# Attention stage: the first half of the transposed scores issued ahead of the next projection, and its exponent ahead of the projection's high part

## The chip, the core and the metric

The kernel runs on one core of one Trainium2 chip. The metric is device time in microseconds (us), from the start of the launch to its end. A core has a matrix engine (TensorE, in the profile PE, with its weight loads shown apart as PEld), a vector engine (VectorE, DVE), an activation engine (ScalarE, ACT), GpSimd (POOL) and a queue engine (SyncE, SP). Each runs its own instruction list in order; they meet only through semaphores. DMAs are issued from SP's list and, for one kind, from ACT's list (shown as ACTq).

## The reference, cut to what matters

The program is a two-layer block: cross attention, a mixture-of-experts feed-forward, an autocorrelation layer and a ternary feed-forward. Only the first, the cross attention, is touched:

```python
x = x + jnp.tanh(g_xattn[0]) * _L0_xattn_ref(_layernorm(x), ctx, ctx, mask, Wq, bq, Wk, bk, Wv, bv, Wo, bo)

q = _split_heads(Q @ Wq.T + bq)          # 128 batches, 16 heads of 16
k = _split_heads(K @ Wk.T + bk)
v = _split_heads(V @ Wv.T + bv)
scores = jnp.einsum('bhqd,bhkd->bhqk', q, k) / np.sqrt(D_HEAD)
scores = jnp.where(mask == 0, -1e9, scores)
attn = jax.nn.softmax(scores, axis=-1)
ctx = jnp.einsum('bhqk,bhkd->bhqd', attn, v)
return ctx @ Wo.T + bo
```

There are 128 batches of 128 rows by 256 columns.

## The kernel before, in words

`cross_attention` is a software pipeline written by hand. The generator `slots` yields one slot after another; in slot s each engine does its share for several batches at different ages. Four slots make one loop body. The order of every engine's list is the order of the calls in its block; there is no scheduler.

In slot s, PE does, in this order: the second half of the transposed scores of batch s-1 (`scores_turned`, L545), `turn_max` for batch s (L643), the transposes of the normalised rows and the context of batch s+6 (`turn_inputs`, L571 and L573), the values of batch s+2 (L558), the first half of the scores of batch s+1 (L531), the weighted sums of batch s-1 (`weigh`, L588 and L592), the second half of the scores (L531), the transpose of the output rows of batch s-2 (`turn_t`, L603), one projection (`project`, L615: queries and keys take turns, each time for two batches), the first half of the transposed scores of batch s (L545), the router's product (L623) and the output projection (L632, L634).

ACT evacuates and activates. Between two slots' worth of PE work it does: `t_out` (L716, after L603), `project_high` (L735, two activations that read the projection's PSUM bank `qk` and write its bf16 high part to `stg`), `exponents(s, 0)` (L687, the exponent of the first half of the transposed scores, out of the bank pair `st` into `pT`), `write_first` (L727, a DMA issued from ACT's own list, which waits until L735 is done), `normalise_in` for batch s+7 (L710, writes `xhat`), `max_out` (L680, for the next slot's batch), `exponents` of the second half (L687), `inputs_high` (L702), `v_out` (L695) and `normalise_out` (L723).

The joints between them that matter here:

- `st` is a single buffer: the next transposed scores wait until the exponent has read it (`exps`).
- `qk` and `stg` are single buffers too: the next projection waits for `sl` (VectorE's low part, L828, which itself waits for `sh`, the high part).
- `turn_inputs` of a slot waits for `xhs`, the `xhat` that ACT's L710 wrote at the end of the slot before.
- `turn_max` waits for `nlo`, which POOL's L505 and L508 make from VectorE's second maximum (L786).
- The staged projections go to DRAM by three DMAs (L727 from ACT, L405 and L408 from SP) and come back as stacks in another layout (four DMAs at L428, every second slot) for the scores of a batch two slots later (`stl`).
- `scores_turned(s, 0)` waits for `negd`: the maxima of batch s, which SP's two DMAs at L440 write into the stacks (`place_max`, after L680).

Of the kernel before, what the change touches and what calls it, by code (L numbers as in the profile page):

```python
# [48 lines left out]
def first(b, k):  # L49

    return isinstance(b, int) and b < k
# [109 lines left out]
def slots(eng, n):  # L161


    for s in range(-AHEAD_ROW, 4):
        yield s, s % 4, s // 4
    with eng.Fori(1, n // 4 - 3) as j:
        for r in range(4):
            yield 4 * j + r, r, j
    for s in range(n - 12, n + 2):
        yield s, s % 4, s // 4  # L170


def inside(b, n):

    return not isinstance(b, int) or 0 <= b < n
# [15 lines left out]
def cross_attention(nc, ctx, K):  # L191
# [11 lines left out]
    n = K.n  # L203
# [173 lines left out]
    def row(b):  # L377
        return K.xres[:, bass.ds(b * D, D)]
# [4 lines left out]
    def projection(s, r, j):  # L383

        which = (r + 1) % 2
        return which, Batch(r, j, 5 - which)
# [3 lines left out]
    def image(which, at, i):  # L390

        return K.stacked[which, bass.ds(at.pair, 1), :, i * DH:(i + 1) * DH, :].rearrange(
            "o t d (b x) -> (o d b) t x", x=2 * PT)
# [4 lines left out]
    with nc.Block() as block:  # L398
# [121 lines left out]
        def _(pe):  # L520
# [14 lines left out]
            def scores_turned(at, u):  # L535
                if u == 0:
                    pe.wait_ge(negd[at.half], 16 * NEGS * (at.pair + 1))
                if not first(at.b, 1) or u:
                    pe.wait_ge(exps, 2 * at.b + u)
                for i in range(NB // 2):  # L540
                    for tt in range(2):
                        rows = slice(64 * tt, 64 * tt + ROWS + 3)
                        cols = slice(at.half * P, (at.half + 1) * P)
                        blk = u * (NB // 2) + i
                        mm = pe.matmul(stbank[:, tt * 512 + i * P:tt * 512 + (i + 1) * P], kst[rows, at.buf, blk, cols],  # L545
                                       qst[rows, at.buf, blk, cols], start=True, stop=True)
                mm.then_inc(stmm, 1)
# [48 lines left out]
            def turn_t(s, b):  # L596
                pe.wait_ge(ts, b + 1)
                if inside(s + AHEAD_TURN, n):
                    pe.wait_ge(xlo, s + AHEAD_TURN + 1)
                else:  # L600
                    pe.wait_ge(lgs, b)
                for c in range(DC):
                    mm = pe.transpose(fbank[:, c * P:(c + 1) * P], t[:, c * P:(c + 1) * P], K.ident[:, :])  # L603
                mm.then_inc(ttm, 1)
# [41 lines left out]
            for s, r, j in slots(pe, n):  # L646
                which, at = projection(s, r, j)
                if inside(s - 1, n):
                    scores_turned(Batch(r, j, -1), 1)
                if inside(s, n):  # L650
                    turn_max(s)
                if inside(s + AHEAD_TURN, n):
                    turn_inputs(s, Batch(r, j, AHEAD_TURN))
                if inside(s + AHEAD_V, n):
                    project_v(s, r, Batch(r, j, AHEAD_V))
                if inside(s + 1, n):
                    scores(Batch(r, j, 1), 0)
                if inside(s - 1, n):
                    weigh(s, Batch(r, j, -1), 0, (r - 1) % 4)
                    weigh(s, Batch(r, j, -1), 1, (r - 1) % 4)  # L660
                if inside(s + 1, n):
                    scores(Batch(r, j, 1), 1)
                if inside(s - 2, n):
                    turn_t(s, s - 2)
                if inside(at.b, n):
                    project(s, which, at)
                if inside(s, n):
                    scores_turned(Batch(r, j, 0), 0)
                if inside(s - 2, n):
                    route(s - 2)  # L670
                if inside(s - 1, n):
                    out_project(s, s - 1)

        @block.scalar
        def _(act):
            def max_out(at):
                act.wait_ge(ngm, at.b + 1)
                if not first(at.b, 1):
                    act.wait_ge(negd[1 - at.half], 16 * NEGS * (at.pair if at.half == 0 else at.pair + 1))
                act.activation(nm[:, :], pvbank[0:2 * H, 0:P], ACT.Copy).then_inc(nms, 1)  # L680

            def exponents(b, u):
                act.wait_ge(stmm, 2 * b + u + 1)
                if not first(b, 1):
                    act.wait_ge(pvs, 2 * b + u - 1)
                act.sem_inc(K.passed, 1)
                act.activation(pT[:, u].rearrange("p t i k -> p (t i k)"), stbank[:, :], ACT.Exp,  # L687
                               bias=maddT[:, bass.ds(b, 1)]).then_inc(exps, 1)

            def v_out(at, buf):  # L690
                act.wait_ge(vmm, at.b + 1)
                if not first(at.b, 4):
                    act.wait_ge(pvs, 2 * at.b - 6)
                to = vz[:, buf].rearrange("p (b t) e -> p b (t e)", t=2).rearrange("p b (x d) -> p b x d", d=DH)
                act.activation(to[:, :, 0:4:3, :], obank[:, 0:D].rearrange("p (b t d) -> p b t d", t=2, d=DH), ACT.Copy  # L695
                               ).then_inc(vzs, 1)

            def inputs_high(at):
                act.wait_ge(tin, at.b + 1)
                if not first(at.b, 4):  # L700
                    act.wait_ge(vmm, at.b - 3)
                act.activation(xT[:, at.buf, :, 0, :, at.half * P:(at.half + 1) * P],  # L702
                               fbank[:, :].rearrange("p (s c k) -> p s c k", s=2, c=DC), ACT.Copy).then_inc(xhi, 1)

            def normalise_in(b):
                act.wait_ge(sh1s, b + 1)
                if not first(b, 1):
                    act.wait_ge(tin, b)
                act.sem_inc(K.passed, 1)
                act.activation(xhat[:, :], row(b), ACT.Identity, bias=sh1[:, 0:1], scale=rs1[:, 0:1]).then_inc(xhs, 1)  # L710

            def t_out(b):
                act.wait_ge(ttm, b + 1)
                if not first(b, 1):
                    act.wait_ge(lgm, b)
                act.activation(tT[:, :], fbank[:, 0:D], ACT.Copy).then_inc(tts, 1)  # L716

            def normalise_out(b):
                act.wait_ge(sh2s, b + 1)
                if not first(b, 1):  # L720
                    act.wait_ge(ttm, b)
                act.sem_inc(K.passed, 1)
                act.activation(t[:, :], row(b), ACT.Identity, bias=sh2[:, 0:1], scale=rs2[:, 0:1]).then_inc(ts, 1)  # L723

            def write_first(s, which, at):
                act.wait_ge(sh, s + 6)
                act.dma_start(image(which, at, 0), staged(0)).then_inc(wrote_first, 16)  # L727

            def project_high(s, which):
                act.wait_ge(pj, s + 6)  # L730
                if not first(s + 5, 1):
                    act.wait_ge(wrote_first, 16 * (s + 5))
                    act.wait_ge(wrote_second, 16 * (s + 5))
                for m in range(DC):
                    cp = act.activation(stg[:, 0, m, :], qkbank[:, m * PT:(m + 1) * PT], ACT.Identity,  # L735
                                        bias=bias[:, which, m:m + 1])
                cp.then_inc(sh, 1)

            for s, r, j in slots(act, n):
                which, at = projection(s, r, j)  # L740
                if inside(s, n):
                    max_out(Batch(r, j, 0))
                if inside(s - 1, n):
                    exponents(s - 1, 1)
                if inside(s + AHEAD_TURN, n):
                    inputs_high(Batch(r, j, AHEAD_TURN))
                if inside(s + AHEAD_V, n):
                    v_out(Batch(r, j, AHEAD_V), (r + AHEAD_V) % 4)
                if inside(s - 2, n):
                    normalise_out(s - 2)  # L750
                    t_out(s - 2)
                if inside(at.b, n):
                    project_high(s, which)
                if inside(s, n):
                    exponents(s, 0)
                if inside(at.b, n):
                    write_first(s, which, at)
                if inside(s + AHEAD_STATS, n):
                    normalise_in(s + AHEAD_STATS)
# [1584 lines left out]
```

## Time and profile before

| | us |
|---|---|
| median of 3 runs | 3376.48 (3372.85 to 3376.53) |
| profiled execution, its own time | 3377.03 |
| profiled execution, span of the trace | 3375.4 |
| attention's steady stretch, 100 to 1100 us: number of slots | 119 |
| PE busy over the span | 2957.9 (88%) |
| VectorE busy over the span | 2268.5 (67%) |
| ScalarE busy over the span | 1762.4 (52%) |

The table's first three rows differ by 1.6 us at most between the profiled time and its span, so what is read from the trace can be set against the runs nearly as it stands. The attention stage is the first part of the span, up to about 1180 us; from the page's slices, PE is there busy in nine tenths of the time or more. A busy share says nothing yet of which wait ends last; for that the timeline is read slot by slot.

### The profile page before, as it was taken

What the parts mean: (1) busy time and instruction counts of PE and PEld (TensorE: products, weight loads), DVE (VectorE), ACT (ScalarE), POOL (GpSimd) and SP (SyncE); (2) the same over time, 40 slices, a digit from 0 to 9 for tenths busy, and PEclk for the clock granted to TensorE, in tenths of its full rate; (3) what the DMA queues carried; (4) which work ended last, traced back from release to release, by engine and by line L of the source; (5) the groups of instructions that cost most, each with busy time, mean ns of one, the idle gap of its engine ahead of it and who ended that gap; (6) DMA issues with size and microseconds to landing.
All of it is one profiled execution on the core that took longest, in us unless ns stands there. A gap on an engine that the chain in (4) does not pass through costs nothing. (4 is left out here: it accounts for less than half of the span.)

```text
span 3375.4 us, 93347 instructions
## 1 busy us (share of the span) xinstructions
PE 2957.9 (88%) x29326; PEld 2104.2 (62%) x29326; DVE 2268.5 (67%) x4966; ACT 1762.4 (52%) x3413; POOL 1089.5 (32%) x2118
## 2 busy tenths in 40 slices
PE   3999999999999610599999999987997979999998
PEld 2777777777777410366666666656885865555554
DVE  3888888888888687222222222226885768999997
ACT  1666666666666345222222222224553338888886
POOL 3233333333333167310111001006774902333333
PEclk8999999999999855799999999998998999999999
DMA  3555555555555132322222221113442652232332
GB/s 96 143 146 146 146 146 146 146 146 146 146 148 149 39 123 97 105 63 56 71 76 76 51 76 53 49 45 99 123 122 80 164 137 79 86 92 88 86 88 63
DMA packets 429024, 348.79 MB, mean 103 GB/s; under 512 B 197459, under 2 KB 404310, under 8 KB 428886
## 3 DMA queue, kind: packets, MB, share of 16 engines
q1 hardware_dynamic: 356342, 244.19, 28.2%
q10 hardware_dynamic: 56448, 54.54, 4.8%
q0 software_dynamic: 16096, 48.25, 4.5%
q8 instruction: 83, 1.36, 0.2%
q14 instruction: 55, 0.45, 0.0%
HBM read 164.73 MB, written 142.77 MB: 91 GB/s over the span
## 5 line engine op out<-in xcount | busy, mean ns | idle before, releaser
L1274 PE MATMUL d_hb<-d_tT,d_w 128*128 128x512 bf16 x1920 | 464.0, 381 | 140.8 <-DMA d_tT<-parts 108.7
L1332 DVE SCALAR_TENSOR_TENSOR d_hT<-d_hb,d_hT 128x512 bf16<-128x512 f32 x320 | 220.9, 692 | 538.1 <-ACT d_hT L1312 538.1
L1312 ACT ACTIVATE d_hT<-d_hb 128x512 bf16<-128x512 f32 x320 | 190.8, 597 | 544.4 <-PE d_hb L1274 543.6
L1286 PE MATMUL d_yb<-d_w,d_hT 128*128 128x256 bf16 x3840 | 458.4, 273 | 0.0
L1286 PEld LDWEIGHTS d_yb<-d_w,d_hT 128*128 128x128 bf16 x3840 | 375.8, 98 | 94.7
L1274 PEld LDWEIGHTS d_hb<-d_tT,d_w 128*128 128x128 bf16 x1920 | 185.2, 98 | 330.0 <-issue 121.2
L786 DVE TENSOR_REDUCE a_negm<-a_s 128x8 f32<-128x1024 f32 x256 | 312.2, 1219 | 97.2 <-PE a_s L531 96.9
L687 ACT ACTIVATE a_pT<-a_st,a_maddT 128x1024 f32<-128x1024 f32 x256 | 285.1, 1114 | 2.8 <-PE a_st L545 1.6
L1948 PE MATMUL h_bank<-h_xT,h_wf 128*128 128x512 bf16 x1024 | 265.3, 382 | 15.8 <-DMA h_xT<-parts 15.8
L1960 PE MATMUL h_bank<-h_wp,h_hT 128*128 128x256 bf16 x2048 | 265.1, 273 | 0.7 <-DVE h_hT L2169 0.7
L1960 PEld LDWEIGHTS h_bank<-h_wp,h_hT 128*128 128x128 bf16 x2048 | 200.3, 98 | 78.1 <-DVE h_hT L2169 1.0
L814 DVE RECIPROCAL a_coT<-a_pv 128x256 f32<-128x256 f32 x128 | 225.0, 1758 | 17.8 <-PE a_pv L592 7.1
L2169 DVE SCALAR_TENSOR_TENSOR h_hT<-h_hf,h_lnw,h_hT 128x512 bf16<-128x512 f32 x256 | 205.4, 812 | 46.7 <-ACT h_hT L2033 46.7
L1470 POOL DMA_INDIRECT e_eo<-eout,e_at x128 | 129.4, 1011 | 263.0 <-DVE e_at L1567 229.3
L1254 POOL CAST d_w<-d_staging 128x2048 bf16<-128x2048 f32 x14 | 26.4, 1884 | 577.6 <-PE d_yb L1286 533.6
L2033 ACT ACTIVATE h_hT<-h_hf,h_lnw 128x512 bf16<-128x512 f32 x256 | 184.8, 722 | 15.7 <-PE h_bank L1960 1.6
L2084 POOL TENSOR_TENSOR h_osb<-h_osb,h_gu 128x256 f32<-128x256 f32 x128 | 116.9, 933 | 215.7 <-DVE h_osb L2203 215.7
L735 ACT ACTIVATE a_stg<-a_qk,a_bias 128x256 bf16<-128x256 f32 x256 | 107.5, 471 | 150.3 <-PE a_qk L615 150.3
L1948 PEld LDWEIGHTS h_bank<-h_xT,h_wf 128*128 128x128 bf16 x1024 | 95.7, 101 | 135.5 <-issue 47.7
L588 PE MATMUL a_pv<-a_pT,a_vz 128*32 128x128 f32 x4096 | 162.3, 276 | 0.8 <-ACT a_nm L680 0.4
L2029 ACT ACTIVATE h_hf<-h_bank 128x512 f32<-128x512 f32 x256 | 149.5, 584 | 21.2 <-PE h_bank L1948 20.2
L592 PE MATMUL a_pv<-a_pT,a_onesz 128*32 128x128 f32 x4096 | 158.9, 273 | 0.0
(293 smaller groups left out, 6275.2 us busy)
## 6 DMA issues: line engine op xcount, KB each, us to landing
stacked<-a_stg SPq DMA_DIRECT2D x256, 128.0 KB
a_qst<-stacked SPq DMA_DIRECT2D x128, 192.0 KB
a_kst<-stacked SPq DMA_DIRECT2D x128, 192.0 KB
parts<-a_zeros SPq DMA_DIRECT2D x128, 160.0 KB
eout<-d_ys ACTq DMA_DIRECT2D x40, 512.0 KB
xres<-x SPq DMA_DIRECT2D x128, 128.0 KB, 2.1
a_cin<-ctx SPq DMA_DIRECT2D x128, 128.0 KB, 2.8
stacked<-a_stg ACTq DMA_DIRECT2D x128, 128.0 KB
```

The costliest lines, as they stand in the source:

```text
L588: pe.matmul(pvbank[32 * i:32 * i + 32, u * P:(u + 1) * P], vz[:, buf, h, :], pT[:, u, tt, i, :], start=tt == 0, stop=tt == 1)
L687: act.activation(pT[:, u].rearrange("p t i k -> p (t i k)"), stbank[:, :], ACT.Exp, bias=maddT[:, bass.ds(b, 1)]).then_inc(exps, 1)
L786: dve.tensor_reduce(negm[:, :, u * half:(u + 1) * half], sbank[:, :].rearrange("p (t i k) -> p t i k", t=2, i=half), AX.X, ALU.max, negate ...
L814: dve.reciprocal(coT[:, :], pvbank[:, D:2 * D]).then_inc(rds, 1)
L1274: mm = pe.matmul(bank[:, 0:G], w1[:, ep, wp, c * FF + f * P:c * FF + (f + 1) * P], tT[:, p, tp, c, :], start=k == 0, stop=k == 5)
L1286: mm = pe.matmul(yb[s][:, 0:D], hT[:, f % RING, hp, s * P:(s + 1) * P], w2[:, ep, wp, f * D:(f + 1) * D], start=f == 0 and hp == 0 and wp ...
L1312: act.activation(hT[:, f % RING, 0, :], hb[f % 2][:, 0:G], ACT.Relu).then_inc(hh, 1)
L1332: dve.scalar_tensor_tensor(hT[:, f % RING, 1, :], hb[f % 2][:, 0:G], 0.0, hT[:, f % RING, 0, :], ALU.max, ALU.subtract).then_inc(hl, 1)
L1948: mm = pe.matmul(hb[f % 2][:, :], wf[:, c, f * P:(f + 1) * P], xT[:, p, part, c, :], start=k == 0, stop=k == 3)
L1960: mm = pe.matmul(y_of(p, s), hT[:, f % RH, part, s * P:(s + 1) * P], wp[:, f, :], start=f == 0 and part == 0 and s % 2 == 0, stop=f == FC ...
L2033: act.activation(hT[:, f % RH, 0, :], hf[:, f, :], ACT.Copy, scale=lnw[:, f:f + 1]).then_inc(hh, 1)
L2169: dve.scalar_tensor_tensor(hT[:, f % RH, 1, :], hf[:, f, :], lnw[:, f:f + 1], hT[:, f % RH, 0, :], ALU.mult, ALU.subtract).then_inc(hl, 1)
```

## The change

Two calls are moved, one in PE's list and one in ACT's. In PE's list `scores_turned(s, 0)` now stands ahead of `project`, directly behind `turn_t`. In ACT's list `exponents(s, 0)` now stands ahead of `project_high`; `write_first` follows `project_high` directly. No instruction is added or taken away apart from one register operation on PE, and no shape, buffer or DMA is changed.

```diff
--- before.py
+++ after.py
@@ -662,10 +662,10 @@
                     scores(Batch(r, j, 1), 1)
                 if inside(s - 2, n):
                     turn_t(s, s - 2)
+                if inside(s, n):
+                    scores_turned(Batch(r, j, 0), 0)
                 if inside(at.b, n):
                     project(s, which, at)
-                if inside(s, n):
-                    scores_turned(Batch(r, j, 0), 0)
                 if inside(s - 2, n):
                     route(s - 2)
                 if inside(s - 1, n):
@@ -749,11 +749,10 @@
                 if inside(s - 2, n):
                     normalise_out(s - 2)
                     t_out(s - 2)
-                if inside(at.b, n):
-                    project_high(s, which)
                 if inside(s, n):
                     exponents(s, 0)
                 if inside(at.b, n):
+                    project_high(s, which)
                     write_first(s, which, at)
                 if inside(s + AHEAD_STATS, n):
                     normalise_in(s + AHEAD_STATS)
```

Here is PE's list in the loop, from the second half of the scores (L531) to the start of the next slot's transposes (L571), before the change. `a_st` is the bank pair of the transposed scores, `a_qk` that of the projection, `a_f` that of the transposes.

```order
L531 MATMUL a_s<-a_kst,a_qst 128x128 x8
L603 MATMUL a_f<-ident,a_t 128x128 x2
L615 MATMUL a_qk<-a_xT,a_wqT 128x256 x12
L545 MATMUL a_st<-a_qst,a_kst 128x128 x8
L623 MATMUL a_f<-a_wr,a_tT 128x8 x2
L632 MATMUL a_o<-a_brow,a_ones 128x256
L634 MATMUL a_o<-a_woT,a_coT 128x256 x2
L545 MATMUL a_st<-a_qst,a_kst 128x128 x8
L643 MATMUL a_pv<-a_identb,a_parts 32x128
L564 REGISTER_ALU
L565 ISA
L571 MATMUL a_f<-ident,a_xhat 128x128 x2
```

The same place after the change:

```order
L531 MATMUL a_s<-a_kst,a_qst 128x128 x8
L603 MATMUL a_f<-ident,a_t 128x128 x2
L545 MATMUL a_st<-a_qst,a_kst 128x128 x8
L615 MATMUL a_qk<-a_xT,a_wqT 128x256 x12
L623 MATMUL a_f<-a_wr,a_tT 128x8 x2
L632 MATMUL a_o<-a_brow,a_ones 128x256
L634 MATMUL a_o<-a_woT,a_coT 128x256 x2
L545 MATMUL a_st<-a_qst,a_kst 128x128 x8
L643 MATMUL a_pv<-a_identb,a_parts 32x128
L564 REGISTER_ALU
L565 ISA
L571 MATMUL a_f<-ident,a_xhat 128x128 x2
```

The eight matmuls of the first L545 have changed places with the twelve of L615; everything else on PE keeps its order.

This is ACT's list in the loop from behind `t_out` (L716) to the activation that writes `xhat` (L710), before the change; the names in brackets are the semaphores waited for (`a_proj_mm`: projection done on PE, `a_scoreT_mm`: transposed scores done, `a_proj_high`: L735 done).

```order
L732 REGISTER_ALU [waits a_proj_mm]
L735 ACTIVATE a_stg<-a_qk,a_bias 128x256 [waits a_high_written_again,a_high_written]
L735 ACTIVATE a_stg<-a_qk,a_bias 128x256
L683 ISA
L685 REGISTER_ALU [waits a_scoreT_mm]
L687 ISA [waits a_pv_mm]
L687 ACTIVATE a_pT<-a_st,a_maddT 128x1024
L727 ISA [waits a_proj_high]
L727 DMA stacked<-a_stg 64x2x512
L706 REGISTER_ALU
L710 ISA [waits a_shift1,a_in_mm]
L710 ACTIVATE a_xhat<-xres,a_sh,a_rs 128x256
```

The same place after the change:

```order
L683 ISA
L685 REGISTER_ALU [waits a_scoreT_mm]
L687 ISA [waits a_pv_mm]
L687 ACTIVATE a_pT<-a_st,a_maddT 128x1024
L732 REGISTER_ALU [waits a_proj_mm]
L735 ACTIVATE a_stg<-a_qk,a_bias 128x256 [waits a_high_written_again,a_high_written]
L735 ACTIVATE a_stg<-a_qk,a_bias 128x256
L727 ISA [waits a_proj_high]
L727 DMA stacked<-a_stg 64x2x512
L706 REGISTER_ALU
L710 ISA [waits a_shift1,a_in_mm]
L710 ACTIVATE a_xhat<-xres,a_sh,a_rs 128x256
```

The exponent (L687) has moved from between the two L735 and the DMA issue (L727) to ahead of the L735; the DMA issue and the activation that writes `xhat` follow the L735 directly.

## Rows read from the trace of the kernel before

**Rows 1.** Busy time by stretch; last line the sum of four stretches, 100 to 1100.
```profile
core 0: us, PE busy (x) PEld busy (x) DVE busy (x) ACT busy (x) POOL busy (x), PEclk, DMA share, GB/s
...
sum 1000.00, PE 973.71 PEld 748.35 DVE 880.23 ACT 670.49 POOL 317.90; mean PE 243.43 PEld 187.09 DVE 220.06 ACT 167.62 POOL 79.47
```

**Rows 2.** Waits, 100 to 1100 us: engine, line, releaser, total, times, longest.
```profile
ACT a_stg L735 <- PE a_qk L615: 126.3, 119, 1.1
...
PEld a_st L545 <- ACT a_pT L687: 40.1, 119, 0.3
...
PE a_f L571 <- ACT a_xhat L710: 14.2, 55, 0.3
```

**Rows 3.** Timeline of one slot: start, duration, engine, line, operation, tiles, idle before.
```profile
612.28 0.20 PEld L571 LDWEIGHTS a_f<-ident,a_xhat 128*128 128x128 f32 x2 [0.19 <-ACT a_xhat L710]
...
613.97 1.23 DVE L786 TENSOR_REDUCE a_negm<-a_s 128x8 f32<-128x1024 f32 x1 [0.58 <-PE a_s L531]
...
616.24 1.30 PEld L615 LDWEIGHTS a_qk<-a_xT,a_wqT 128*128 128x128 bf16 x12
...
616.54 0.38 ACT L716 ACTIVATE a_tT<-a_f 128x256 f32<-128x256 f32 x1 [0.83 <-PE a_f L603]
...
617.75 0.22 PEld L545 LDWEIGHTS a_st<-a_qst,a_kst 51*128 51x128 bf16 x8 [0.21 <-issue]
...
618.00 0.84 ACT L735 ACTIVATE a_stg<-a_qk,a_bias 128x256 bf16<-128x256 f32 x2 [1.07 <-PE a_qk L615]
618.01 1.22 DVE L786 TENSOR_REDUCE a_negm<-a_s 128x8 f32<-128x1024 f32 x1
618.07 0.52 PEld L623 LDWEIGHTS a_f<-a_wr,a_tT 128*128 128x128 f32 x4
...
618.73 1.11 ACT L687 ACTIVATE a_pT<-a_st,a_maddT 128x1024 f32<-128x1024 f32 x1
...
619.00 0.56 ACTq L727 DMA_DIRECT2D stacked<-a_stg  x1
...
619.22 0.87 DVE L828 SCALAR_TENSOR_TENSOR a_stg<-a_qk,a_bias,a_stg 128x256 bf16<-128x256 f32 x2
...
619.86 0.60 ACT L710 ACTIVATE a_xhat<-xres,a_sh,a_rs 128x256 f32 x1
619.89 0.23 PEld L545 LDWEIGHTS a_st<-a_qst,a_kst 51*128 51x128 bf16 x8 [0.34 <-ACT a_pT L687]
...
620.22 0.09 PEld L643 LDWEIGHTS a_pv<-a_identb,a_parts 128*32 128x32 bf16 x1
...
620.69 0.20 PEld L571 LDWEIGHTS a_f<-ident,a_xhat 128*128 128x128 f32 x2 [0.38 <-issue]
```

**Rows 4.** Timeline: the same loads at L571 in the neighbouring slots.
```profile
604.06 0.20 PEld L571 LDWEIGHTS a_f<-ident,a_xhat 128*128 128x128 f32 x2 [0.36 <-issue]
...
628.97 0.20 PEld L571 LDWEIGHTS a_f<-ident,a_xhat 128*128 128x128 f32 x2 [0.24 <-ACT a_xhat L710]
...
637.65 0.20 PEld L571 LDWEIGHTS a_f<-ident,a_xhat 128*128 128x128 f32 x2 [0.36 <-issue]
```

**Rows 5.** Timeline: the DMA issue and L710 one slot later.
```profile
627.45 0.58 ACTq L727 DMA_DIRECT2D stacked<-a_stg  x1
...
628.32 0.60 ACT L710 ACTIVATE a_xhat<-xres,a_sh,a_rs 128x256 f32 x1
```

**Rows 6.** Timeline: first scores (L531) in two slots, and SP's DMAs at L440.
```profile
613.52 0.22 PEld L531 LDWEIGHTS a_s<-a_kst,a_qst 49*128 49x128 bf16 x8 [0.21 <-issue]
...
630.50 0.23 PEld L531 LDWEIGHTS a_s<-a_kst,a_qst 49*128 49x128 bf16 x8 [0.49 <-issue]
630.51 0.40 PE L531 MATMUL a_s<-a_kst,a_qst 49*128 49x128 bf16 x8 [0.22 <-DMA a_kst<-stacked]
...
630.69 1.48 SPq L440 DMA_DIRECT2D a_qst<-a_nm  x2
```

**Rows 7.** DMA issues of the page: KB each, median us to landing.
```profile
xres<-x SPq DMA_DIRECT2D x128, 128.0 KB, 2.1
```

## The prediction

> **What bounds the kernel now.** I read the busy times by stretch first. In the steady part of the attention stage PE is busy 973.71 of 1000 us, VectorE 880.23, ScalarE 670.49, at a granted clock of 1.00 [rows 1]: PE looks like the bound, and 26 us of gaps like all there is to win. The list of waits names who keeps PE: its weight loads at L545, the second half of the transposed scores, wait 119 times, 40.1 us in all, for the exponent L687, and L571 waits for `xhat` of ACT's L710 [rows 2]. 119 slots in 1000 us are 8.40 us a slot. That list also shows ACT idle 126.3 us ahead of L735, for the projection on PE. The change seems made from these two lines.
>
> A total says how long a wait is, not whether the slot's length hangs on it. So I follow one slot in the timeline [rows 3]. PE starts L571 at 612.28 and the projection L615 at 616.24: 3.96, matmuls with no wait for ACT's late work between. ACT's L735 starts at 618.00, 1.76 after the projection; it takes 0.84, to 618.84. L727 waits for exactly that, and its issue starts 0.16 later, at 619.00, and holds ACT's list for 0.56, to 619.56. L710 starts 0.30 behind it, at 619.86, takes 0.60, and PE's next L571 starts 0.23 after its end, at 620.69. The sum 3.96 + 1.76 + 0.84 + 0.16 + 0.56 + 0.30 + 0.60 + 0.23 = 8.41 is the whole slot: a closed ring PE, ACT, PE.
>
> Where is the exponent in it? L687 ran from 618.73 to 619.84, and L710 came 0.02 later [rows 3]. Two paths thus end together at L710: the exponent, and the DMA issue plus 0.30. One slot on, the issue ends at 628.03 and L710 starts at 628.32, again 0.29 after it [rows 5], though this issue took 0.58. The constant distance speaks for the issue as the one that binds. The wait of 0.34 at L545 lies beside the ring, not in it: behind that L545 PE does L643 at 620.22 and then stands until `xhat` is there at 620.46, and L571 shows 0.38 of idle load time [rows 3].
>
> The other slots: L571 starts at 604.06, 612.28, 620.69, 628.97, 637.65 [rows 3, 4], distances 8.22, 8.41, 8.28 and 8.68. In the last one L531 came 1.53 after L571 (630.50 less 628.97) where it came 1.24 after it in the slot at 612.28 (613.52), with a wait for the DMA of the stacks [rows 6]: 0.29 from another chain. Without it the ring gives 8.22, 8.41, 8.28 and 8.39, mean 8.33. The stage's 8.40 is this and 0.07 of such waits.
>
> **The change part by part.**
>
> PE, `scores_turned(s, 0)` ahead of the projection. Its eight matmuls hold the list for 0.32 (L545 at 617.75, L623 at 618.07, rows 3). They now stand inside the ring, in the stretch from L571 to L615, where before they came behind the projection and beside ACT's work. The projection starts 0.32 later after L571: +0.32 a slot on the ring. L623, L634 and what follows keep their place, as L545 and L615 only exchange theirs.
>
> ACT, `exponents(s, 0)` ahead of `project_high`. In the slot of rows 3 the transposed scores would start at 616.24 and be done about 0.4 later; L716 holds ACT until 616.92; the exponent then runs 1.11, to about 618.05. The projection is ready for L735 at 618.00 + 0.32 = 618.32. The exponent is hidden in ACT's old wait of 1.07 [rows 3] with 0.27 to spare; if the scores came later than that by x, L735 and the ring would be x later too. Behind L735 nothing gets shorter: L735 ends at 619.16, the issue of L727 stands at 619.32 to 619.88, L710 at 620.18 to 620.78, L571 at 621.01 instead of 620.69. That is the step that decides: the exponent leaves the place ahead of L710, but it was there in the shadow of L735's end, the wait for it and the DMA issue, which stay.
>
> PE's second L545. Its wait for the exponent goes (0.34 a slot in rows 2 and 3). It starts right behind L634, and next in time is L643, which needs POOL's maxima, and then L571, which needs `xhat`, now 0.32 later. The 0.34 reappears as idle time at L643 and L571. Worth nothing.
>
> VectorE and SP. L828 needs L735's end, now at 619.16, and VectorE's L786 before it ends at 619.23 [rows 3]: at most 0.1 later, against a slot that is 0.32 longer. SP's two writes of the staged projection are released by the same events. So the chain through DRAM that costs 0.07 a slot at present keeps its length while the slots grow, and I take its waits as gone: -0.07. Bounds: 0 (they stay) and -0.07.
>
> The wait for the maxima (`negd`). The first transposed scores now ask for them a projection, 1.5 us, earlier. In the slot of rows 6 SP issues the two DMAs from 630.69 to 632.17, and their landing isn't shown. The nearest row is a 128 KB load with 2.1 us from issue to landing [rows 7]; from the start of the second issue, about 631.4, that would be 633.5, and PE would ask at about 633.2: L615's place is 2.72 behind L531 (616.24 less 613.52), and 630.50 + 2.72 = 633.22. Up to 0.3 late with the ring before, in the one slot of four in which SP runs late, and these DMAs carry 4 KB, not 128. Bounds per slot on the mean: 0 and 0.08. I take 0, as the slots get longer while SP's list does not, which puts SP ahead.
>
> Sum: the ring's mean of 8.33 + 0.32 = 8.65 a slot against 8.40. The moved pair exists where a slot has both a batch to score and one to project, about 124 slots (128 batches less those at the end whose projection lies behind). 124 x 0.25 = 31 us. The profiled execution took 3377.03, which is the median but for 0.6. 3376.5 + 31.5 = 3408.
>
> A rule that speaks for the change: the Trainium skill (Perfetto Trace Analysis, section Optimization Strategy) says to take the busiest engine, look at its gaps and let what blocks them finish sooner. Here the busiest engine is PE and the gap L545 behind L687; by that rule the sum would be -0.34 a slot. The trace agrees that the gap is there and says that the slot doesn't hang on it. The skill (DMA: Bandwidth & Descriptors, Issuing engines are not separate DMA queues) also calls the sequencer's time for starting a DMA usually small relative to the DMA; in this ring it is 0.56 us, nearly one L710.
>
> **The rivals.**
>
> A, faster: the issue of L727 does not hold L710; L710 was released by the exponent (0.02 before it). Then with the exponent early L710 runs right behind L735, from 619.2, and the ring is 3.96 + 0.32 + 1.76 + 0.84 + 0.60 + 0.23 = 7.71. The next ring then decides: VectorE's L786 at 613.97, its second one to POOL and L643 at 620.22, L571 at least 0.2 later, and L786 again 1.69 behind L571 (613.97 less 612.28): 6.25 + 0.2 + 1.69 = 8.14. 124 x (8.40 - 8.14) = 32 faster: 3344. For it: the tie of 0.02. Against: 0.30 and 0.29 behind two issues of different length.
>
> B, no change: the pace is really set by the chain through DRAM (rows 6), and the 0.32 fills its slack. Then 8.40 stays, 3377. For it: a wait in the one slot of the four. Against: the ring closes to the hundredth in rows 3 without it, and what it adds to the mean is 0.07, so for most slots it ends before the ring does. A version of it is a ring that has 0.32 of slack in ACT's queue that I haven't seen.
>
> C, slower still: the maxima land late for the earlier L545, and PE holds projection and all behind it. From about 0.3 late in one slot of four it costs 0.08 a slot, with the waits of the stacks also staying (0.07): 3408 + 19 = 3427. It is decided by whether SP's L440 lands by 2.7 us after L531.
>
> **How the numbers follow.** Forecast (the ring grows by about 0.25) 0.80, A 0.06, B 0.07, C 0.07. Predicted 3408. The likeliest one's own range is 3398 to 3418: 124 slots by 0.17 to 0.34. Towards C it reaches to 3424; towards B to 3396; A and the bulk of B stay out, about 0.15. A measurement of this kernel can tell about 0.2%, 7 us, from no change. Faster 0.06, within 0.2% 0.07, slower 0.87.
>
> **What would show it.** Right: slots of about 8.65; L571 waiting longer for L710, and the wait of L545 on L687 gone; L687 ended before L735 starts; L710 again 0.29 to 0.30 behind L727's issue and 1.02 behind L735's end; L615 4.28 behind L571; ACT's idle time ahead of L735 cut to about 0.3; waits of L531 on DMA nearly gone. Wrong: L710 starting before the issue ends (A); L531 waiting on DMA in most slots with the old pace (B); L545 waiting for a DMA of `a_nm` (C).

## The result and the profile after

The changed kernel takes 3418.2 us (median of 4 runs, 3416.57 to 3423.77), the kernel before in the same comparison 3374.66 us (4 runs). The ratio is 1.0132 with a 95% interval of 1.0115 to 1.015: 43.5 us slower. The forecast was 3408, 31.5 slower, with a range of 3396 to 3424; the time lies at the upper end of the likeliest case's own range, 3398 to 3418. The kernel before had other medians in later comparisons (3378.4 to 3380.8), so the experiments below are told by their ratios to the runs of before that stood beside them.

The same list of waits as in [rows 2], now of the changed kernel, from 100 to 1100 us (engine, line, releaser, total us, times, longest):

```profile
ACT a_xhat L710 <- issue: 116.2, 112, 1.1
DVE a_negm L785 <- PE a_s L531: 113.7, 115, 1.1
PE a_f L571 <- ACT a_xhat L710: 78.3, 114, 0.8
...
PEld a_st L545 <- issue: 56.8, 227, 0.3
...
ACT a_stg L735 <- PE a_qk L615: 21.3, 114, 0.2
...
PEld a_st L545 <- DMA a_qst<-a_nm: 0.2, 1, 0.2
```

The wait of L545 for the exponent L687 (40.1 us before) is gone from the list, and ACT's wait ahead of L735 has fallen from 126.3 to 21.3 us. By these two lines the change seems to have done what it set out to do. For the first of them that is only a change of name. "PEld a_st L545 <- issue" ("issue" is idle time for which no engine is named) stood at 25.1 us in 119 times before and is 56.8 in 227 now. In the timeline the second L545 starts 1.06 behind L634 in both kernels, with 0.34 idle ahead of it before ([rows 3]) and 0.33 now. Before:

```profile
618.83 0.73 PEld L634 LDWEIGHTS a_o<-a_woT,a_coT 128*128 128x128 f32 x4
```

After:

```profile
622.41 0.73 PEld L634 LDWEIGHTS a_o<-a_woT,a_coT 128*128 128x128 f32 x4
...
623.47 0.23 PEld L545 LDWEIGHTS a_st<-a_qst,a_kst 51*128 51x128 bf16 x8 [0.33 <-issue]
```

In the changed kernel the exponent has long been over by then. The 0.34 was thus PE's own gap behind L634: the exponent happened to end in it, and there was next to nothing to win.

The losses stand in other lines. PE's wait for `xhat` at L571 has grown from 14.2 us in 55 times to 78.3 in 114, and 114 slots fit into the 1000 us instead of 119. A new line is ACT's own: L710 stands idle 1.04 us each time for "issue", which no engine releases. It is taken to be the DMA issue L727 in ACT's list; the run with the issue moved, below, bears that out. Waits of L531 for the stacks no longer appear.

One slot of the changed kernel, the counterpart of [rows 3] (start, duration, engine, line, operation, idle before; rows of other work left out):

```profile
615.96 0.20 PEld L571 LDWEIGHTS a_f<-ident,a_xhat 128*128 128x128 f32 x2 [0.76 <-ACT a_xhat L710]
...
619.74 0.20 PEld L603 LDWEIGHTS a_f<-ident,a_t 128*128 128x128 f32 x2
...
620.11 0.22 PEld L545 LDWEIGHTS a_st<-a_qst,a_kst 51*128 51x128 bf16 x8 [0.17 <-issue]
...
620.44 1.21 PEld L615 LDWEIGHTS a_qk<-a_xT,a_wqT 128*128 128x128 bf16 x12
...
620.80 1.11 ACT L687 ACTIVATE a_pT<-a_st,a_maddT 128x1024 f32<-128x1024 f32 x1 [0.20 <-issue]
...
622.10 0.84 ACT L735 ACTIVATE a_stg<-a_qk,a_bias 128x256 bf16<-128x256 f32 x2 [0.19 <-PE a_qk L615]
...
623.11 0.55 ACTq L727 DMA_DIRECT2D stacked<-a_stg  x1
...
623.97 0.60 ACT L710 ACTIVATE a_xhat<-xres,a_sh,a_rs 128x256 f32 x1 [1.03 <-issue]
...
624.78 0.20 PEld L571 LDWEIGHTS a_f<-ident,a_xhat 128*128 128x128 f32 x2 [0.89 <-issue]
```

The ring is read as before: L571 to L615 is 4.48 (it was 3.96), L615 to L735 1.66 (1.76), L735 0.84, then 0.17 to the issue, the issue 0.55, 0.31 to L710, L710 0.60, 0.21 to L571. Together 8.82, the length of this slot; 1000 us by 114 slots are 8.77 on the mean, where 8.65 was forecast. From L735 on nothing differs from [rows 3] by more than 0.02. The exponent is over at 621.91, 0.19 before L735 starts. What has grown is only PE's stretch ahead of the projection.

### The profile page after: what moved, and what is told of

Its sections match the earlier page's. It is cut to its first block and busy times, and to the rows that moved or that the text cites. A ratio compares the mean times of both kernels' runs of the same rounds, so it can differ in the third digit from the quotient of the medians.

```text
span 3422.2 us, 93182 instructions
## 1 busy us (share of the span) xinstructions
PE 2930.4 (86%) x29161; PEld 2100.4 (61%) x29326; DVE 2267.0 (66%) x4966; ACT 1759.1 (51%) x3413; POOL 1091.5 (32%) x2118
## 5 line engine op out<-in xcount | busy, mean ns | idle before, releaser
L1273 PE MATMUL d_hb<-d_tT,d_w 128*128 128x512 bf16 x1820 | 448.0, 381 | 148.6 <-DMA d_tT<-parts 109.8
L687 ACT ACTIVATE a_pT<-a_st,a_maddT 128x1024 f32<-128x1024 f32 x256 | 282.9, 1105 | 31.4 <-issue 22.7
L1947 PE MATMUL h_bank<-h_xT,h_wf 128*128 128x512 bf16 x960 | 250.2, 381 | 26.1 <-DMA h_xT<-parts 16.1
L505 POOL CAST a_parts<-a_negm 128x16 bf16<-128x16 f32 x128 | 25.7, 201 | 432.1 <-DVE a_negm L785 432.1
```

Of the source, the lines that this page charges most:

```text
L1273: mm = pe.matmul(bank[:, 0:G], w1[:, ep, wp, c * FF + f * P:c * FF + (f + 1) * P], tT[:, p, tp, c, :], start=k == 0, stop=k == 5)
L1947: mm = pe.matmul(hb[f % 2][:, :], wf[:, c, f * P:(f + 1) * P], xT[:, p, part, c, :], start=k == 0, stop=k == 3)
```

## The experiments

**Which half of the change costs.** The first run makes only PE's move:

```diff
@@ PE
+                if inside(s, n):
+                    scores_turned(Batch(r, j, 0), 0)
                 if inside(at.b, n):
                     project(s, which, at)
-                if inside(s, n):
-                    scores_turned(Batch(r, j, 0), 0)
```

> Before, with only PE's move: scores_turned(s, 0) ahead of project; ACT keeps project_high, exponents, write_first. Theory 1 (the ring PE projection, L735, issue of L727, L710, L571 sets the slot, and PE's move alone lengthens it): the slot is 8.76 us as after the full change, L571 to L615 4.48 instead of 3.96, total 3414 to 3422. Theory 2 (the loss comes from ACT's move, since the exponent now stands ahead of the projection's high part and holds it up): no loss here, 3370 to 3380, slot 8.40.

Measured: ratio 1.0128 (1.0111 to 1.0145), the whole loss of the full change; the median of 3423.06 us is 1 above the range that was expected. Its timeline, the same lines:

```profile
661.09 0.20 PEld L571 LDWEIGHTS a_f<-ident,a_xhat 128*128 128x128 f32 x2 [0.36 <-issue]
...
665.24 0.23 PEld L545 LDWEIGHTS a_st<-a_qst,a_kst 51*128 51x128 bf16 x8 [0.17 <-issue]
665.57 1.21 PEld L615 LDWEIGHTS a_qk<-a_xT,a_wkT 128*128 128x128 bf16 x12
...
667.23 0.84 ACT L735 ACTIVATE a_stg<-a_qk,a_bias 128x256 bf16<-128x256 f32 x2 [1.50 <-PE a_qk L615]
...
667.54 0.73 PEld L634 LDWEIGHTS a_o<-a_woT,a_coT 128*128 128x128 f32 x4
...
667.96 1.12 ACT L687 ACTIVATE a_pT<-a_st,a_maddT 128x1024 f32<-128x1024 f32 x1
...
668.24 0.56 ACTq L727 DMA_DIRECT2D stacked<-a_stg  x1
...
669.09 0.60 ACT L710 ACTIVATE a_xhat<-xres,a_sh,a_rs 128x256 f32 x1
669.13 0.23 PEld L545 LDWEIGHTS a_st<-a_qst,a_kst 51*128 51x128 bf16 x8 [0.86 <-ACT a_pT L687]
...
669.74 0.20 PEld L571 LDWEIGHTS a_f<-ident,a_xhat 128*128 128x128 f32 x2 [0.19 <-ACT a_xhat L710]
```

L571 to L615 is again 4.48, and L571 comes 8.65 later. Here the exponent still stands behind L735, and L545 shows 0.86 of idle time ahead of it. It starts 1.59 behind L634 instead of 1.06, so 0.53 of the 0.86 is a real wait for the exponent. In the changed kernel that wait is nothing. Both kernels take the same time: 0.53 us a slot of a visible wait on the busiest engine is worth nothing here, since it lies beside the ring.

The second run makes only ACT's move (`exponents(s, 0)` ahead of `project_high`, PE's list as before):

> Before, with only ACT's move: exponents(s, 0) ahead of project_high; PE keeps project ahead of scores_turned. Theory 1: L735 must now wait for the exponent of scores that come behind the projection on PE: L687 starts 0.7 behind L545, runs 1.11, and L735 comes 1.6 later in the ring: slot about 9.9, total 3550 to 3580. Theory 2 (ACT's move costs what the full change costs): slot 8.76, about 3418. If ACT's list has slack there: 3375.

Measured: 3784.59 us, one run, +406 us beside 3378.4, much more than either theory said. L735 did come late as theory 1 has it (the exponent held ACT until 1.11 behind its start, which is 0.69 behind L545). L735 starts 3.22 behind L615, 1.46 more than before. The slot, from one L615 at 612.59 to the next at 623.99, grew to 11.40, not 9.9; 84 slots in 1000 us are 11.9 on the mean. The rest is put down to PE's clock, in the last section. So ACT's order can't go with the old order on PE but at this price: ACT's move needs PE's, and PE's alone makes the loss. Here too L545 starts 1.06 behind L634, with 0.33 of idle time that the profile puts down to the exponent, though that had ended 0.34 before (614.79 + 1.11 = 615.90, against 616.24).

**Whether the DMA issue closes the ring.** In the changed kernel `write_first` goes behind `normalise_in`:

```diff
@@ ACT
                     exponents(s, 0)
                 if inside(at.b, n):
                     project_high(s, which)
-                    write_first(s, which, at)
                 if inside(s + AHEAD_STATS, n):
                     normalise_in(s + AHEAD_STATS)
+                if inside(at.b, n):
+                    write_first(s, which, at)
```

> The changed kernel, with write_first (L727's DMA issue) behind normalise_in (L710) in ACT's list. Theory 1: the issue leaves the ring: 4.48 + 1.66 + 0.84 + 0.05 + 0.60 + 0.23 = 7.86, which no longer binds; then the chain through DRAM (stacks) decides at about 8.40 a slot and L531 waits for the DMA in most second slots: 3368 to 3382. If that chain has more slack than I think, VectorE's ring of 8.14 decides: 3344. Theory 3 (the loss is PE's own, the gap ahead of L545 and its wait, whatever ACT does): stays at 3414 to 3422.

Measured: ratio 1.0005 (0.9996 to 1.0015). The whole loss is gone, with PE's order still that of the change. Its timeline:

```profile
616.53 0.84 ACT L735 ACTIVATE a_stg<-a_qk,a_bias 128x256 bf16<-128x256 f32 x2 [0.19 <-PE a_qk L615]
617.26 0.60 ACT L710 ACTIVATE a_xhat<-xres,a_sh,a_rs 128x256 f32 x1
617.54 0.55 ACTq L727 DMA_DIRECT2D stacked<-a_stg  x1
```

L710 starts 0.73 behind L735's start, where it was 1.87 in the changed kernel: 1.14 earlier for the place of one DMA issue. The issue itself still takes 0.55, now mostly while L710 runs. What decides instead is in the waits:

```profile
PEld a_s L531 <- issue: 89.8, 234, 1.5
...
PE a_s L531 <- DMA a_kst<-stacked: 38.7, 58, 1.2
```

L531 waits in every second slot for the stacks, as foreseen. L571 now starts 0.23 behind L643 (618.46 after 618.23) with no wait for `xhat`.

The same edit in the kernel before:

> The kernel before, with write_first (L727's DMA issue) behind normalise_in (L710). Theory 1 (exponent and issue tie at L710 before the change): L710 now starts directly at the exponent's end, at most 0.02 to 0.07 a slot earlier; total 3366 to 3378. If only the issue bound and the exponent did not, L710 could come up to 0.9 earlier and the total would fall as far as the next chain lets it, below 3366.

Measured: ratio 0.9969 (0.996 to 0.9979), about 10 us less, 0.08 a slot, just above the 0.07 that theory 1 gave at most. In the changed kernel the same edit won some 43 (1.0005 against 1.0132). The lines of one slot show why it is so little here, and it isn't a tie:

```profile
611.45 0.20 PEld L571 LDWEIGHTS a_f<-ident,a_xhat 128*128 128x128 f32 x2 [0.29 <-issue]
...
617.16 0.84 ACT L735 ACTIVATE a_stg<-a_qk,a_bias 128x256 bf16<-128x256 f32 x2 [1.07 <-PE a_qk L615]
...
617.89 1.11 ACT L687 ACTIVATE a_pT<-a_st,a_maddT 128x1024 f32<-128x1024 f32 x1
...
618.89 0.61 ACT L710 ACTIVATE a_xhat<-xres,a_sh,a_rs 128x256 f32 x1
...
619.06 0.23 PEld L545 LDWEIGHTS a_st<-a_qst,a_kst 51*128 51x128 bf16 x8 [0.34 <-ACT a_pT L687]
...
619.39 0.09 PEld L643 LDWEIGHTS a_pv<-a_identb,a_parts 128*32 128x32 bf16 x1
...
619.55 0.20 PEld L571 LDWEIGHTS a_f<-ident,a_xhat 128*128 128x128 f32 x2
```

L710 starts 1.73 behind L735's start, where it was 1.86 in [rows 3], and 0.11 before the exponent's end is written down. So in the kernel before it was the issue that bound, by 0.13 or so. L571 comes 0.16 behind L643, so PE's own list closes this slot, in 8.10. What the ring gives up, the stacks take back in other slots: PE's wait at L531 for `stacked` is 16.3 us in 37 times here, 6.4 in 18 in the kernel before. The runs with both edits, below, show what is left when that goes too.

**The step the forecast sized wrong.** In the changed kernel L545 goes one place further ahead:

```diff
@@ PE
                     scores(Batch(r, j, 1), 1)
-                if inside(s - 2, n):
-                    turn_t(s, s - 2)
                 if inside(s, n):
                     scores_turned(Batch(r, j, 0), 0)
+                if inside(s - 2, n):
+                    turn_t(s, s - 2)
```

> The changed kernel, with scores_turned(s, 0) one place further ahead, directly behind the second scores (L531) and ahead of turn_t (L603). Both L531 and L545 work on tiles of 49 to 51 rows, L603 and L615 on 128 rows. Theory 4 (the 0.2 us that the forecast missed is a gap where PE goes from 128-row tiles to the short ones, moved into the ring between L603 and L545): that gap is gone, L603 and L615 follow each other as before, L571 to L615 is 4.2 to 4.3 instead of 4.48, slot 8.55 to 8.66 instead of 8.76: 18 to 32 us over the kernel before. Theory 5 (the 0.2 us is the wait for the maxima, negd, which come late for the earlier L545): it asks still earlier, so no gain or worse: 43 us or more over the kernel before.

Measured: ratio 1.0063 (1.0043 to 1.0082), about 21 us over before; half the loss is gone. Its timeline:

```profile
660.87 0.20 PEld L571 LDWEIGHTS a_f<-ident,a_xhat 128*128 128x128 f32 x2 [0.57 <-ACT a_xhat L710]
...
664.33 0.23 PEld L531 LDWEIGHTS a_s<-a_kst,a_qst 49*128 49x128 bf16 x8 [0.20 <-issue]
664.51 0.27 PEld L545 LDWEIGHTS a_st<-a_qst,a_kst 51*128 51x128 bf16 x8
664.88 0.20 PEld L603 LDWEIGHTS a_f<-ident,a_t 128*128 128x128 f32 x2
665.05 1.30 PEld L615 LDWEIGHTS a_qk<-a_xT,a_wqT 128*128 128x128 bf16 x12
```

Between L531 and L545, both on short tiles, there is no gap: L545 starts 0.18 behind L531. L603 and L615, both of 128 rows, are 0.17 apart as in the kernel before. L571 to L615 is 4.18, 0.30 less than in the changed kernel. The matmuls are the same: the difference is how often the list goes from one kind of tile to the other inside the ring. Of the 0.30, 0.09 comes back between L615 and L735 (1.76, in the changed kernel 1.66 to 1.67), so the ring is 0.21 shorter. Theory 5 falls, as L545 now asks for the maxima even earlier and the kernel is faster; it does wait for them here, 7.9 us in 29 times, which is 0.07 a slot of the gain lost.

**Towards a faster kernel.** With the issue out of the ring the chain through DRAM is next. Its stacks go out behind a small mask DMA in SP's list; the next runs put that behind the four stack DMAs (the wait for the free buffer stays ahead of them):

```diff
@@ SP
-                    read_masks(Batch(r, j, 2))
+                    buffer_free(Batch(r, j, 2))
                     read_stacks(s, Batch(r, j, 2))
+                    read_masks(Batch(r, j, 2))
```

First the changed kernel with both the issue last and the masks last:

> The changed kernel with the issue of L727 behind L710, and in SP's list the mask DMA (8 KB) issued behind the four stack DMAs instead of ahead of them. If the chain through DRAM set that kernel's pace by when SP issues the stacks: they go out 0.65 to 0.75 us sooner in every second slot, the slot falls from 8.47 to about 8.12, 25 to 35 us less than before. If their landing is set by how fast the DMA engines move the bytes, not by the issue: no gain, 0 to 5 us over before.

Measured: ratio 0.9959 (0.9945 to 0.9974), about 14 us less than before, half of what was expected. All of it in one, with L545 ahead of `turn_t` as well:

> All together: the first transposed scores directly behind the second scores, the exponent ahead of the projection's high part, the issue of L727 behind L710, the mask DMA behind the stacks. With no ring through ACT's late work left, VectorE's ring of 8.14 or the chain through DRAM at about 8.12 decides: 28 to 38 us less than before. If PE's exponent-free order still gains nothing over the kernel before with the same two list changes: as that one.

Measured: ratio 1.0005 (0.9995 to 1.0016), no gain at all, 30 or more short of the forecast. The waits of the first of the two (its lines stand 3 higher: L548 is the transposed scores' L545):

```profile
PEld a_st L548 <- DMA a_qst<-a_nm: 35.6, 56, 1.0
...
PE a_st L548 <- DMA a_qst<-a_nm: 21.8, 48, 0.8
...
PE a_s L534 <- DMA a_kst<-mask_rows: 3.8, 11, 0.6
```

and of the second:

```profile
PEld a_st L548 <- DMA a_qst<-a_nm: 54.4, 56, 1.4
...
PE a_s L534 <- DMA a_kst<-mask_rows: 5.9, 18, 0.6
```

This is rival C: the transposed scores, put ahead of the projection, wait in every second slot for the maxima that SP brings, 0.64 and 0.97 us each time, and the projection waits behind them. It was absent from the changed kernel (one wait of 0.2 us, in slots of 8.77) and small where only the issue was moved (8.3 us in 32 times); it grows as the slots get shorter, though no run changed the slot's length alone. I expected VectorE's ring to be next and had not carried rival C over to the faster kernels; moving L545 forward once more made the wait longer.

The kernel before with the same two list changes keeps L545 behind the projection:

> The kernel before with the issue of L727 behind L710 and the mask DMA behind the four stack DMAs. Its own rings allow about 8.18 a slot (it ran at 8.36 with waits for the stacks): if those waits go, 25 to 30 us less than before. If the landing isn't set by the issue: 10 us less than before, as without the mask's move.

Measured: ratio 0.9902 (0.9884 to 0.9919), about 33 us less than before by the ratio, the fastest of all; its median is 3348.37 us, 30.6 below that of before. No line of its waits names a DMA, and none names `xhat`, for which PE waited 14.2 us at L571 in the kernel before. In 62 of 118 slots the load of `xhat` starts 0.16 behind the load of L643 (here L646). So with both chains out of the way it seems to be mostly PE's own list that sets the pace; what holds the other slots 0.15 to 0.22 longer was not looked into. So the order that the change replaced is the better one in all four pairs of runs: 1 against 1.0132 as they are, 0.9969 against 1.0005 with the issue last, 0.997 against 1.0114 with the masks last, 0.9902 against 0.9959 with both.

**The masks alone.** Two runs put only the mask DMA behind the stacks, in the kernel before and in the changed one:

> The kernel before, with only the mask DMA behind the four stack DMAs in SP's list. Theory 1 (before the change the ring through L727's issue gives 8.33 a slot and waits for the stacks another 0.07): the waits go, the ring stays: 5 to 11 us less than before. If the chain through DRAM set the pace and the ring had slack: as much as the same edit brought beside the moved issue, about 20 us less.

Measured: ratio 0.997 (0.9957 to 0.9982), about 10 us less, 0.08 a slot; the prediction read 0.07 of waits for the stacks from [rows 6].

> The changed kernel, with only the mask DMA behind the four stack DMAs. Theory 1 (the ring of 8.76 leaves the chain through DRAM well behind it): nothing, 40 to 47 us over the kernel before. If part of the change's loss were waits of the DRAM chain: 20 to 38 us over before.

Measured: ratio 1.0114 (1.0098 to 1.0131), about 38.5 us over before, a little under the 40 to 47 expected. The loss stays: the intervals with and without the edit overlap (1.0132 without it), and in both traces PE waits 78.3 us in 114 times for `xhat`. The chain through DRAM has no part in the changed kernel's pace.

Each of the two edits brings about 10 us in the kernel before, and both together 33. Two chains lie close to each other there, and taking out one leaves the other. Behind both of them, it seems, lies PE's own list.

## Why the prediction was right, and where one step was off

- **The ring** PE projection, L735, issue of L727, L710, L571: shown. The changed kernel closes it to 8.82 in the slot read, and moving the issue alone removes the loss.
- **PE's wait for the exponent is worth nothing**: right, and for a stronger reason than the one given. The prediction let the 0.34 go and come back as idle time at L643 and L571. It never went: L545 stands 1.06 behind L634 with 0.33 of idle time in the changed kernel too, so the exponent cost PE nothing there to begin with. Where the wait was real, 0.53 in the run with PE's move alone, it was beside the ring as foreseen.
- **The tie at L710**: the prediction let the exponent and the issue end together, 0.02 apart. Activations in ACT's list overlap by 0.11 in the profile ([rows 3]: L735 ends at 618.84, L687 starts at 618.73), and with the issue moved L710 starts 1.73 behind L735 and not 1.86. The issue bound by 0.13; the forecast chose it rightly.
- **The exponent hides in ACT's wait**: right, with 0.19 to spare, where 0.27 was worked out.
- **The waits for the stacks go**: right. They are gone from the waits of after, and the masks' edit is worth 0.08 a slot in the kernel before and nothing that can be told in the changed one; 0.07 was taken.
- **VectorE and SP**: L571 still follows L710 and not VectorE, as forecast.
- **The price of the moved L545**: this is the term that was mis-sized. I took 0.32, the distance from L545 to L623 in [rows 3], where L545 stood behind the projection. Measured are 0.52 on L571 to L615 less 0.10 on L615 to L735, together 0.42. Before, L615's first load ran under L603's last matmul, 0.17 behind L603; now L545 stands there, and its load starts 0.37 behind L603. [Rows 3] had the gap in plain sight, as 0.21 of idle ahead of L545 behind the 128-row L615, outside the ring. I moved the matmuls and left their gap. With 0.10 more in each of 124 slots the sum is 31.5 + 12.4 = 43.9, against 43.5 measured. (The 0.10 given back: L615's load no longer starts ahead of its matmul, so the distance from load to L735 is shorter by that.) The Trainium skill has the rule that I should have weighed: TensorEngine Tiling (Array Packing), section Key Properties, says that changing the tiling mode drains the engine. The run with the tiles together agrees: 0.30 off the stretch, 0.21 off the ring. That it is the drain, and not something else between the two kinds of tile, no run here shows.
- **The rivals**: A fell, as L710 starts 0.31 behind the issue's end. B fell, as the time moved and the masks' edit does nothing for the changed kernel. C did not happen at this pace, and does in kernels 0.7 to 1.7% faster. As for A's next ring, VectorE's of 8.14: with the issue moved in the kernel before, PE's own list closed a slot in 8.10, so that ring was put too long, if it binds at all.

## What to carry to other kernels

An idle time with a releaser's name isn't yet a wait for it: compare the distance to the engine's own previous work with a kernel in which the releaser comes early. Follow the slot back from instruction to instruction until the distances add up to the period; only a wait inside that ring is worth removing, however long another one is. When an instruction is moved, take its price from its new neighbours, not from the old place: here the gap between 128-row and short tiles moved with it. A DMA issue in a compute engine's list costs more than its 0.55 us where the next activation is waited for: here L710 came 1.14 earlier with the issue one place later, and the kernel was 43 us faster, up to where the next chain held it.

## What the runs showed of the hardware

The run with ACT's move alone lost 1.5 us more than its ring explains in the slot read. Stretches of one slot (busy us of PE, PE loads, VectorE, ACT and POOL; then the granted clock as a share of 2.4 GHz, DMA share and GB/s):

```profile
617.00:618.50 1.50, 0.00 (x0) 0.02 (x1) 1.50 (x5) 0.83 (x3) 0.00 (x0) 1.00 0.29 100
618.50:620.00 1.50, 1.49 (x8) 1.23 (x9) 0.45 (x3) 0.92 (x1) 0.68 (x2) 0.54 0.47 164
620.00:621.50 1.50, 1.50 (x20) 0.81 (x22) 0.14 (x1) 0.63 (x2) 1.12 (x6) 0.50 0.01 3
621.50:623.00 1.50, 1.50 (x52) 1.47 (x48) 1.50 (x2) 0.73 (x2) 0.46 (x2) 0.82 0.38 101
623.00:624.50 1.50, 1.50 (x38) 1.15 (x27) 1.04 (x2) 0.20 (x1) 0.00 (x0) 1.00 1.14 257
```

PE does nothing from 617.0 to 618.5, waiting for `xhat`, and runs its next stretches at a granted clock of 0.54 and 0.50, which is 1.2 GHz instead of 2.4, before it is back at 1.00 at 623. The six matmuls of L558 take 1.48 us there and 0.82 in the kernel before:

```profile
618.48 0.20 PEld L571 LDWEIGHTS a_f<-ident,a_xhat 128*128 128x128 f32 x2 [1.82 <-issue]
...
619.29 1.48 PE L558 MATMUL a_o<-a_wvT,a_xT 128*128 128x256 bf16 x6
```

In the changed kernel, with an idle load time of 0.76 to 0.89 at the same place, the granted clock over the same 1000 us is 1.00, and here it is 0.79. The slot of 11.40 is 3.22 from L615 to L735, 2.67 on to L571 at 618.48, and 5.51 from there to the next L615. The last of these is 3.96 in the kernel before; its 1.55 more are the part that the ring doesn't explain. The wait in each slot thus costs PE more than its own length. That the clock is the cause is inferred from these stretches; no run took the clock away by itself.

The short tiles' gap is the second: 0.37 from L603 to a short-tile L545, 0.17 from L603 to a 128-row L615, and 0.18 from a short-tile L531 to L545. The third is that the activations of ACT's list overlap in the profile where nothing stands between them: L710 starts 0.11 before the end of L735 or L687 with the issue behind it.
